# Weight splits of the last attention batch spread out, and its routing chain hooked to other expert blocks

**Profile.** How to read it: one execution, slowest core, us unless ns; L and a number is a source line. 1 busy time by engine, 2 the same in 40 slices (tenths; PEclk the granted TensorE clock), 3 DMA queues, 4 the chain that set the end, 5 groups by cost and what they waited for, 6 DMA issues and landing times.

```text
span 983.2 us, 16052 instructions
## 1 busy us (share of the span) xinstructions
PE 915.2 (93%) x5204; PEld 539.6 (55%) x5204; DVE 687.0 (70%) x1126; ACT 500.0 (51%) x796; POOL 663.3 (67%) x414
## 2 busy tenths in 40 slices
PE   4999999999999999999999999999998999798695
PEld 2655545555555555655555555555555555446473
DVE  4685647787578748784878667874787777867674
ACT  3555536655375546643664547454753365525242
POOL 3677666858587658776785858675875768626464
PEclk9999999999999999999999999999998999999797
DMA  4411111101000101111010100010110222232530
GB/s 75 103 41 23 23 24 24 23 23 44 22 22 22 44 1 23 22 38 27 22 22 22 44 22 22 22 44 6 31 26 13 79 60 72 67 78 57 137 94 24
DMA packets 70628, 39.12 MB, mean 40 GB/s; under 512 B 40369, under 2 KB 59957, under 8 KB 70592
## 3 DMA queue, kind: packets, MB, share of 16 engines
q1 hardware_dynamic: 63648, 31.31, 13.7%
q0 software_dynamic: 2816, 6.32, 2.0%
q10 hardware_dynamic: 4128, 1.05, 0.6%
HBM read 29.45 MB, written 9.19 MB: 39 GB/s over the span
## 4 chain that ended last, share of the span: by engine, by line
PE 69%; issue 8%; DVE 8%; POOL 6%; DMA 4%; SPq 3%; ACT 2%; POOLq 0%; DVEq 0%; ACTq 0%
PE W L1060 16%; PE logits L1043 14%; PE W L1086 6%; PE logits L1032 5%; PE logits L1049 4%; PE logits L1070 3%; POOL prob_sums L1559 2%; PE W L1016 2%; PE W L1017 2%; PE W L1018 2%; SPq L954 2%; DMA den<-den_rows 2%; PE logits L1022 2%; PE W L623 2%; DVE negmax L1394 2%
## 5 line engine op out<-in xcount | busy, mean ns | idle before, releaser
L1559 POOL TENSOR_TENSOR prob_sums<-prob_sums,probs 128x1024 f32<-128x1024 f32 x127 | 302.8, 2384 | 12.0
L1270 ACT ACTIVATE probs<-logits 128x1024 f32<-128x1024 f32 x256 | 262.4, 1026 | 73.6 <-PE logits L1049 49.4
L1555 POOL TENSOR_TENSOR prob_sums<-probs 128x1024 f32<-128x1024 f32 x64 | 152.3, 2380 | 211.8 <-ACT probs L1270 208.1
L1394 DVE TENSOR_REDUCE negmax<-logits 128x2 fp32r<-128x1024 f32 x193 | 231.4, 1213 | 55.5 <-PE logits L1032 53.9
L1060 PE MATMUL W<-probs,V 128*64 128x512 f32 x1024 | 234.8, 601 | 0.0
L1043 PE MATMUL logits<-qk 64*128 64x512 f32 x1536 | 228.3, 402 | 4.0 <-DVE qk L1389 3.4
L1043 PEld LDWEIGHTS logits<-qk 64*128 64x128 f32 x1536 | 131.8, 185 | 64.0 <-issue 37.1
L1060 PEld LDWEIGHTS W<-probs,V 128*64 128x64 f32 x1024 | 68.3, 137 | 128.1 <-issue 120.3
L1399 DVE COPY V<-logits 128x512 f32<-128x512 f32 x62 | 42.7, 689 | 132.1 <-PE logits L1024 131.8
L1265 ACT ACTIVATE qk<-W 128x512 fp32r<-128x512 f32 x126 | 75.3, 598 | 94.7 <-PE W L1018 88.5
L1275 ACT ACTIVATE out_T<-W 128x512 f32<-128x512 f32 x62 | 37.1, 598 | 154.8 <-PE W L1060 154.2
(11 more groups left out here) (199 smaller groups left out, 1139.8 us busy)
## 6 DMA issues: line engine op xcount, KB each, us to landing
rden_rows<-rden_rows_dram SPq DMA_DIRECT2D x62, 256.0 KB, 3.9
probs<-sorted_rows_dram SPq DMA_DIRECT2D x40, 64.5 KB, 1.9
staging<-sorted_rows_dram SPq DMA_DIRECT2D x40, 64.0 KB, 1.8
sorted_rows_dram<-filling SPq DMA_DIRECT2D x16, 128.5 KB, 3.4
x_all<-in_x SPq DMA_DIRECT2D x8, 256.0 KB, 3.9
shift<-negmax SPq DMA_DIRECT2D x128, 2.0 KB, 2.0
den<-den_rows SPq DMA_DIRECT2D x124, 2.0 KB
x_all<-in_up_w SPq DMA_DIRECT2D x6, 256.0 KB, 2.9
```

Of the source, the lines that this page charges most:

```text
L1270: nc.scalar.activation(probs[:, p % 2, :, u, :], logits_area(u)[:, :, :], ACT.Exp, scale=0.125).then_inc(s["exp_done"], 1)
L1394: nc.vector.tensor_reduce(negmax[:, p % 2, :, j], maxima_area(j, head)[:, :, :], AX.X, ALU.max, negate=True).then_inc(s["max_done"], 1)
L1555: nc.gpsimd.tensor_tensor(total, probs[:, p % 2, :, 0, :], probs[:, p % 2, :, 1, :], ALU.add).then_inc(s["sums_step"], 1)
L1559: nc.gpsimd.tensor_tensor(total, total, probs[:, p % 2, :, u, :], ALU.add).then_inc(s["sums_step"], 1)
```

**Old kernel.**

- time, median of 3 runs: 984.7 us (982.26 to 994.72)
- profiled execution: 984.97 us, span 983.2 us
- TensorE (PE) busy: 915.2 us (93%)
- VectorE (DVE) busy: 687.0 us (70%)
- GpSimd (POOL) busy: 663.3 us (67%)
- ScalarE (ACT) busy: 500.0 us (51%)
- chain that ended last: PE 69%, issue 8%, DVE 8%, POOL 6%, DMA 4%

**Task.**

```python
# x: (8, 512, 128); 16 heads of 64; 8 experts, 128 -> 2*256 -> 128
def attention(q_in):                       # q_in = layernorm(x)
    q = einsum('bnd,hde->bhne', q_in, Wq) / 8
    k = einsum('bmd,hde->bhme', q_in, Wk)
    v = einsum('bmd,hde->bhme', q_in, Wv)
    out = einsum('bhnm,bhme->bnhe', softmax(q @ k.T), v)
    return swapaxes(out, -1, -2).reshape(B, N, 1024) @ Wp + bp
def experts(x2):                           # x2 = layernorm(x)
    xr = rms_norm(x2, scale)
    ids = argmin(dist2(xr, centroids))     # one expert for each token
    a, g = split(xr @ up_w[ids], 2)
    return (a * silu(g)) @ down_w[ids] + x2
x = x + attention(layernorm(x))
x = x + experts(layernorm(x))
```

**Change tried.** Expert by expert, in the order 4 to 7 and then 0 to 3, the up weights are split in iterations 0 to 7 of the last batch, each behind a semaphore of its own; before, ScalarE waited for all eight loads and split them in iteration six. The down weights are loaded and split in four quarters instead of two halves, the loads in iteration five. The projection of the last batch goes to a bank of its own: pairs 0 to 3 in iteration six, 4 and 5 behind the last attention scores, 6 and 7 at block 0. The hooks of the routing chain go to blocks 1, 6, 8, 9, 10 and 11 on TensorE and VectorE, where they were at 2, 8, 10 and 12; normalising is done in two halves at blocks 3 and 4 of ScalarE, and the table computation is cut into counting, ordering and placing, at blocks 9, 10 and 11 of VectorE. The high and low parts lie in other tensors than before, and two loads of the rest of a row are issued later.

```diff
-    def normalise(act, g, at):
+    def normalise(act, g, at, kinds=(1, 0)):
         act.wait_ge(s["rstd_ready"], g + 1)
-        for kind, (out, done) in ((1, (xs, "xs_ready")), (0, (xn, "xn_ready"))):
+        for kind in kinds:
+            out, done = ((xn, "xn_ready"), (xs, "xs_ready"))[kind]
...
+    UP_ORDER = (4, 5, 6, 7, 0, 1, 2, 3)
...
+    def load_up(sp, n):
+        if n == 0:
             sp.wait_ge(routing.base_ready, 2 * (LAST - 1))
-        sp.dma_start(up_raw(e), dram["up_w"][e]).then_inc(s["up_in"], 16)
-
-    def load_down(sp, half):
-
-        sp.wait_ge(s["up_lo_done"], 4 * half + 4)
-        sp.dma_start(down_raw(half), dram["down_w"].rearrange("e (c f) d -> f (e c) d", c=CH)
-                     [:, HALF * half:HALF * half + HALF, :]).then_inc(s["down_in"], 16)
+        sp.dma_start(up_raw(UP_ORDER[n]), dram["up_w"][UP_ORDER[n]]).then_inc(s_up[n], 16)
+
+    def load_down(sp, q):
+
+        sp.wait_ge(s["up_lo_done"], q + 1)
+        sp.dma_start(down_raw(q).rearrange("f (a d) -> f a d", d=D),
+                     dram["down_w"].rearrange("e (c f) d -> f (e c) d", c=CH)
+                     [:, QUARTER * q:QUARTER * q + QUARTER, :]).then_inc(s_down[q], 16)
...
-        for j in range(RUN, EARLY):
+        for j in range(RUN, EARLY - 2):
...
+        for j in range(EARLY - 2, EARLY):
+            load_rest(sp, regs[1], j)
...
+        if j == 1:
+            pe.wait_ge(*projection_read)
...
+    def up_high(act, n):
+        act.wait_ge(s_up[n], 16)
+        e = UP_ORDER[n]
...
+    def count_blocks(dve, phase):
...
+    def order_blocks(dve, phase):
...
+    def place_blocks(dve, phase):
...
-                    if last and i == 7:
-                        experts.load_down(sp, 0)
-                        experts.load_down(sp, 1)
+                    if last and i == 5:
+                        for q in range(4):
+                            experts.load_down(sp, q)
...
+                    if last and i == 6:
+                        pe.wait_ge(s["max_done"], 32 * b + 31)
+                        out_project(area[1][:, 1, :], range(4), lambda p: (s["scaled"], 4 * b + 1 + p // 2))
...
-            last_denominators(area[1][:, 1, :], [prob_sums[:, 1], probs[:, 1, :, 3, :]])
+            last_denominators(SIDE2, [prob_sums[:, 1], probs[:, 1, :, 3, :]])
             experts.transpose_block(pe, 0)
             experts.transpose_block(pe, 1)
+            out_project(area[1][:, 1, :], (4, 5), lambda p: (s["scaled"], 4 * LAST + 3))
             pe.wait_ge(*routing.bank_read("places", LAST - 1))
             pe.wait_ge(*routing.bank_read("totals", LAST - 1))
-            out_project(W0, range(6), lambda p: (s["scaled"], 4 * LAST + 1 + p // 2))
             pe.wait_ge(s["last_scaled"], 1)
             attend(W1, 7, LAST)
             experts.products(pe, {
-                0: lambda: out_project(W0, (6, 7), lambda p: (s["last_scaled"], p - 5)),
-                2: lambda: transpose_out(W0, LAST),
-                8: lambda: routing.transpose_rows(pe, W0, LAST),
-                10: lambda: routing.centroid_products(pe, W0, rowT, LAST),
-                12: lambda: routing.places(pe, W0[:, 0:32], W0[:, 64:72], LAST),
-            })
+                0: lambda: out_project(area[1][:, 1, :], (6, 7), lambda p: (s["last_scaled"], p - 5)),
+                1: lambda: transpose_out(W0, LAST),
+                6: lambda: routing.transpose_rows(pe, W0, LAST),
+                8: lambda: routing.centroid_products(pe, W0, rowT, LAST),
+                9: lambda: routing.places(pe, W0[:, 0:32], W0[:, 64:72], LAST),
+            }, (s["proj_copied"], NB))
...
-                    if last and i == 6:
-                        for e in range(4):
-                            experts.up_high(act, e)
                     if not (first and i == 0 or last and i == 7):
                         out_copy(i - 1, b)
-                    if last and i == 6:
-                        for e in range(4, 8):
-                            experts.up_high(act, e)
-                    if last and i == 7:
-                        experts.down_high(act, 0)
-                        experts.down_high(act, 1)
+                    if last and i >= 6:
+                        experts.down_high(act, 2 * i - 12)
+                        experts.down_high(act, 2 * i - 11)
                     if not (last and i >= 6):
                         high("q", i + 2, b)
                         high("k", i + 2, b)
+                    if last and i < 4:
+                        experts.up_high(act, i)
+                    elif last and i < 6:
+                        experts.up_high(act, 2 * i - 4)
+                        experts.up_high(act, 2 * i - 3)
...
-                1: lambda: proj_copy(W0, LAST),
-                6: lambda: routing.normalise(act, LAST, TILES * LAST),
-                8: lambda: routing.rows_hi(act, W0, rowT, LAST),
-                9: lambda: routing.squares_r(act, LAST),
+                0: lambda: proj_copy(area[1][:, 1, :], LAST),
+                3: lambda: routing.normalise(act, LAST, TILES * LAST, (1,)),
+                4: lambda: routing.normalise(act, LAST, TILES * LAST, (0,)),
+                6: lambda: routing.rows_hi(act, W0, rowT, LAST),
+                7: lambda: routing.squares_r(act, LAST),
...
-                        for e in range(4, 8):
-                            experts.up_low(dve, e)
+                        experts.up_low(dve, 7)
+                        experts.down_low(dve, 1)
...
-                        experts.tables(dve, 0)
-                    if last and i == 6:
-                        for e in range(4):
-                            experts.up_low(dve, e)
+                        experts.count_blocks(dve, 0)
+                        experts.order_blocks(dve, 0)
+                        experts.place_blocks(dve, 0)
...
+                        if last and i in (0, 1, 2, 3, 5):
+                            experts.up_low(dve, i - (i == 5))
+                        if last and i == 6:
+                            experts.up_low(dve, 5)
+                            experts.up_low(dve, 6)
+                            experts.down_low(dve, 0)
...
-                nc.vector.reciprocal(rden_rows[:, pair - 6, :], area[1][:, pair - 6, :]).then_inc(s["last_rden"], 1)
+                nc.vector.reciprocal(rden_rows[:, pair - 6, :], area[1][:, 0, :] if pair == 6 else SIDE2).then_inc(s["last_rden"], 1)
+                if pair == 6:
+                    experts.down_low(dve, 2)
                 if pair == 7:
-                    experts.down_low(dve, 1)
+                    experts.down_low(dve, 3)
                     experts.xb_lo(dve, 0)
                     experts.xb_lo(dve, 1)
                 dve.wait_ge(s["last_rden"], pair - 5)
                 dve.wait_ge(s["av_done"], 8 * LAST + pair + 1)
                 nc.vector.tensor_tensor(out_T[:, pair, :], W1, rden_rows[:, pair - 6, :], ALU.mult
                                         ).then_inc(s["last_scaled"], 1)
-                if pair == 6:
-                    experts.down_low(dve, 0)
...
-                experts.tables(dve, 1)
+                experts.count_blocks(dve, 1)
 
             experts.lows_and_results(dve, {
-                2: add_residual,
-                8: lambda: routing.rows_lo(dve, W0, rowT, LAST),
-                10: choose_experts,
-                12: place_rows,
+                1: add_residual,
+                6: lambda: routing.rows_lo(dve, W0, rowT, LAST),
+                8: choose_experts,
+                9: place_rows,
+                10: lambda: experts.order_blocks(dve, 1),
+                11: lambda: experts.place_blocks(dve, 1),
...
+            routing.inverse_std(pool, LAST)
             experts.rows_out(pool, {
-                0: lambda: routing.inverse_std(pool, LAST),
-                4: lambda: routing.scaled_rows(pool, LAST),
-                5: lambda: routing.residual(pool, LAST, TILES * LAST),
-                10: lambda: routing.send(pool, LAST),
+                1: lambda: routing.scaled_rows(pool, LAST),
+                2: lambda: routing.residual(pool, LAST, TILES * LAST),
+                6: lambda: routing.send(pool, LAST),
```

More of the change, by code:

```diff
@@ L413, in make_experts @@
     weights, qk, area = t["weights"], t["qk"], t["area"]
-    up_hi = weights[:, 0:NE * sh.F2]
-    up_lo = sb("up_lo", [P, NE * sh.F2], F32R)
-    down_rows = weights[:, NE * sh.F2:2 * NE * sh.F2]
+    up_hi = sb("up_hi", [P, NE * sh.F2], F32R)
+    up_lo = weights[:, NE * sh.F2:2 * NE * sh.F2]
+    down_rows = weights[:, 0:NE * sh.F2]
     down = down_rows.rearrange("f (c s d) -> f c s d", s=2, d=D)
-    HALF = NE * CH // 2
+    QUARTER = NE * CH // 4
     xb = t["staging"][:, 1, :].rearrange("p (u d) -> p u d", d=D)
@@ L458, in make_experts @@
     yb = area[3][:, 1, :]
-    names = """up_in down_in up_hi_done down_hi_done up_lo_done down_lo_done held block_no_done fill_done empty_out
```

(91 more changed lines are left out.)

**After the run.** The kernel now needs 0.52% less time.

The changed kernel took 982.44 us (median of 20 runs, 974.6 to 987.2); the kernel before took 985.88 us in 20 runs (980.29 to 996.39). The ratio of the two, estimated from all these runs, is 0.9948, with a 95% interval of 0.9924 to 0.9972: about 5.1 us of 985.9 less (2.8 to 7.5), clear of the noise and inside the forecast range of 970 to 984. The two medians by themselves are 3.4 us apart.

What follows compares the result with a forecast made beforehand. TensorE was taken to bound the last batch's attention, but not its end, and VectorE to pace the expert blocks. The terms, -4.5 - 3 + 1 = -6.5 us, gave 978 us, range 970 to 984.

Steps and rivals of the forecast that it cites:

- Term one: End of the last batch's attention: last attention matmuls and first expert block come about 4.5 us earlier, not the full 5.35.
- The named wait of 5.35 us: Last batch's end: TensorE's placing matmul idles 5.35 us for the routing's comparison, behind VectorE's 10.44 us of four splits.
- the projection is moved and not saved: Eight projection matmuls go ahead of the scores of pair seven; about 3.5 us is moved, with no time saved.
- VectorE doesn't become free: Iterations six and seven: three experts and two down-weight quarters still split, about 13 us at 2.6 each, before the 3.36 us reciprocal.
- The reason itself: Last batch: splitting one expert an iteration earlier, in VectorE's spare time, should remove TensorE's 5.35 us wait.
- Term two: Last batch's iterations: early splits that meet GpSimd's sums stick out of the spare time in two or three; 1 us lost.
- a split that meets GpSimd's sums takes 2.6 us and sticks out of the spare time: Last batch on VectorE: such a split takes 2.6 us and exceeds the spare time in two or three iterations; 1 us lost.
- The rival in the forecast: Five early splits delay copies TensorE needs by 6.5 us, divided tables only spread the stall: about 989 us; no separate chance.
- Term three: Expert phase: tables cut in three over blocks nine to eleven and normalising in two fill other engines' idle time; 3 us gained.
- The reason given first: Expert phase: block tables hold TensorE up for 5.04 us; cutting them in three is part of the 3 us gain.
- the forecast's own rival: Expert phase: divided tables only spread the same stall; part of the case for about 989 us, no separate chance.

Runs made afterwards that it cites:

- the execution that took 1005.04 us: Kernel before, with only the choice of experts put ahead of the four up-weight splits in iteration six; one execution, turn 27.92 us, whole 1005.04 us.

**Why the prediction was right, and where its terms were not.**

The forecast was 978 us with a range of 970 to 984, a gain of 6.5 us; measured were 982.44 us and a gain of about 5.1 us. Direction and total held, but two of its three terms were far off in size: the first gain was 3.8 us larger than forecast and the loss 6.8 us larger. That they cancelled in part, and the total with them came out near, was luck.

**The main cause of the outcome.** The change gains about 12.4 us from the attention matmuls of iteration six on (8.27 up to the first expert block, 3.33 in the first sixteen blocks, 0.78 after them) and loses 7.78 us in the iterations before, so that 4.60 us remain. The 8.27 us come from the choice of experts, which VectorE now makes ahead of its splits (4.6 us), and from projection matmuls that now fill a wait of TensorE (3.6 us). The loss is an order between two engines: VectorE's split of an expert stands ahead of its copy of V and waits for ScalarE's high half, which stands behind the q and k copies; the copy of V came 3.2 to 4.3 us late, and TensorE waited for it. The loss was 6.6 to 7.8 us in four profiles of this order. With VectorE's early splits put behind its own copies, and nothing else changed, the stretch that had grown from 75.20 to 82.98 us took 76.99 us and the whole kernel 975.85 us, 0.9872 of the kernel before (0.9812 to 0.9931).

**Term one, the last attention and the turn to the experts: 4.5 us forecast, 8.27 measured.** The named wait of 5.35 us did go. What failed:

- The step "the projection is moved and not saved". With it put back behind the last scores the stretch from the attention matmuls of iteration six to the first expert block took 27.89 us instead of 24.27 (32.54 before): TensorE then stood 2.89 us waiting for the row of maxima, and ran at a lower clock behind it. Work that is moved into a wait does save time. A wait of 1.44 us stood there in the profile before, though the forecast did not look for it.
- The step "VectorE doesn't become free", with 2.6 us for each of five remaining splits, about 13 us. They took 5.5 us (1.28 for two, then 0.68, 0.68 and 2.88): all but the last began in a gap of GpSimd, from 853.51 to 855.59 us. In the kernel before, four such splits took 10.44 us while GpSimd was adding up probabilities and scaling the attention output. The Trainium skill, page "SBUF — State Buffer", section "SBUF: two separate sides", says that a VectorE instruction with two SBUF inputs and a GpSimd instruction that reads SBUF exclude each other for a whole instruction. By that rule the trace agrees: the 2.88 us split began at 855.89, GpSimd's own instruction ran from 855.59 to 858.22, and the split ended 0.55 us after that.
- The reason itself, that the early splits are what removes the wait. In the kernel before, with only the choice of experts put ahead of the splits and all the splits left where they were, the same stretch took 27.92 us. That small reordering, which the change contains as well, gives 4.62 of the 8.27 us, without the 7.78 us that the early splits cost. With the splits spread as well, and the projection still behind the last scores, it took 27.89 us: the spreading gave nothing further there. The other 3.62 us are the projection's.

**Term two, the early splits: 1 us of loss forecast, 7.78 measured.** The step that failed is "a split that meets GpSimd's sums takes 2.6 us and sticks out of the spare time". The early splits took 0.7 to 0.8 us; none took 2.6. I asked how long an instruction runs and how much spare time its engine has, and not what it waits for: VectorE stood idle for 5.78 us and 4.76 us in iterations 0 and 1 of the last batch, with the copy of V that TensorE needs next behind it in the queue. TensorE waited 3.84 us in four pieces, and part of the rest is lost clock: behind its longest wait, 2.05 us, six score matmuls took 1.65 us instead of 0.86. About 1.9 us stand in no wait and no lower clock and stay open. With ScalarE's high half alone made earlier in iterations 1 to 3, 2.7 of the 3.6 us lost behind the value products of iteration 1 came back, so it is the wait and not the split's own time. The rival in the forecast, splits whose own length delays the copies by 6.5 us, named the right copies and had nearly the right loss, but for the wrong reason.

**Term three, the routing chain at other blocks: 3 us forecast, 3.33 measured (4.1 with the last blocks).** The size was right, within the 1 or 2 us by which these blocks differ between profiles of the same code. With the chain put back at its old blocks in the changed kernel, the first sixteen blocks took 50.75 us instead of 45.00. The reason given first, the tables cut in three, was not: with the tables in one piece at block nine they took 45.56 us, although TensorE stood 4.65 us in one wait there. Its waits for VectorE in these blocks summed to 9.8 us with the tables in one piece and to 9.8 us in three: the cut moves the wait and does not shorten it, as the forecast's own rival had it. Which of the other moves carries the gain, the earlier blocks, the divided normalising or the order of the loads, stays open.

**What to carry to other kernels.**

When work is moved into the spare time of an engine, look at what its first instruction waits for on another engine, and at what stands behind it in its own queue: an instruction of 0.7 us placed ahead of a copy held that copy back by 3.2 to 4.3 us. Put such filler behind the instructions that the bottleneck needs next. Before spreading work to remove a wait, try to put the short step that is waited for ahead of the long one; and if matmuls have to be done anyway, put them where TensorE waits for a transfer. Here the choice ahead of the splits gave 4.6 us of that stretch by itself, and the projection in the wait 3.6 us more; a kernel with these two and without the early splits was not built.

**What the runs showed of the hardware that was not expected.**

**One wait in each batch has two lengths, and it is a wait for VectorE.** In iteration six of each batch but the last TensorE begins on the rows of the next batch, and waits in its program for their high half from ScalarE and their low half from VectorE. The profile puts this wait down to "issue", which means only that it found no releaser. It is 4.45 us in batch six before the change and 2.11 us after it. TensorE, VectorE and GpSimd there, before and then after:

```profile
742.26 0.76 PE L1022 MATMUL logits<-weights,xT_hi 128*128 128x512 f32 x1 [4.45 <-issue]
742.82 0.63 PE L1023 MATMUL logits<-weights,xT_hi 128*128 128x512 f32 x1
...
736.79 2.39 DVE L308 TENSOR_TENSOR near<-near,rank 128x32 f32<-128x32 f32 x1
739.43 2.12 DVE L310 TENSOR_TENSOR chosen<-near,first 128x32 bf16<-128x32 f32 x1
741.48 0.68 DVE L1383 TENSOR_TENSOR xT_lo<-W,xT_hi 128x512 fp32r<-128x512 f32 x1
...
734.34 4.79 POOL L1559 TENSOR_TENSOR prob_sums<-prob_sums,probs 128x1024 f32<-128x1024 f32 x2
```

```profile
740.48 0.47 PE L1045 MATMUL logits<-weights,xT_hi 128*128 128x512 f32 x1 [2.11 <-issue]
740.80 0.39 PE L1046 MATMUL logits<-weights,xT_hi 128*128 128x512 f32 x1
...
737.33 0.19 DVE L309 TENSOR_TENSOR near<-near,rank 128x32 f32<-128x32 f32 x1
737.78 2.00 DVE L311 TENSOR_TENSOR chosen<-near,first 128x32 bf16<-128x32 f32 x1
739.71 0.68 DVE L1409 TENSOR_TENSOR xT_lo<-W,xT_hi 128x512 fp32r<-128x512 f32 x1
```

In all 48 such waits of the eight profiles (batches one to six) the matmul starts 0.09 to 0.11 us after VectorE's low half has ended, and ahead of that half VectorE makes the choice of experts, in small instructions; the first batch has no choice to make there, and no wait. Two of these take 0.19 us, or over 2 us where a GpSimd instruction is running: before the change the first of them ended at 739.18 us, GpSimd's addition at 739.13. In the 36 waits of 2.11 to 2.51 us one of the two is long, in the 12 of 4.42 to 4.61 us both are. Why a batch falls on one side or the other was not found.

Behind the long wait of the profile before, the matmuls take 0.63 us instead of 0.39. From one of these waits to the next it is 105.6 to 105.7 us in all batches of the changed kernel's profile, and 109.3 to 110.0 us in the execution that took 1005.04 us, where all six are long, so a long one costs about 4 us. That kernel differs from the one before only in its last batch; of the 23.3 us that it lost ahead of it, 4.1 were lost in the first batch, where one wait for the copy of V was 2.4 us instead of 0.5, and 19.2 in five more long waits. The profile before has one long wait and the changed one none, and from it the 3.60 us of the comparison above come: the changed kernel was 0.56 us behind at the attention matmuls ahead of the wait. It is why whole-kernel times of one execution say little about an effect of 5 us here, while the stretches do. It is also worth a change of its own, which was not run: with VectorE's low half ahead of the choice, a wait of at least 2.11 us in each of six batches might go, some 13 us by this estimate.

**A short wait can cost more than its length.** Behind 2.89 us of waiting (with the projection put back), groups of six score matmuls took 1.07 and 1.63 us where they take 0.86 otherwise, and behind 2.05 us of waiting (with the early splits) 1.65 us. Behind the 2.11 us in the changed kernel's batch six the matmuls still took 0.39 us, so not every wait of this length does it.
